# Running the node chunks four steps behind the edge groups in the second stage of a graph network kernel

## The diff under test

The nodes of step k become chunk k-4 (`BEHIND`); the edges stay where they were. So the first four steps hold edges alone, and four steps with nodes alone follow the last edges. Quads are counted by a new function, since steps no longer all have three. In SyncE's list the node load now comes after the load of the same blocks. The core of the diff:

```diff
+BEHIND = 4
+        def quads_before(k):
+            if not isinstance(k, int):
+                return 3 * k - 2 * BEHIND
+            return min(k, SB + 1) + 2 * min(max(k - BEHIND, 0), SB + 1)
+
         def quad_of(k, q):
-            return 3 * k + q
+            return quads_before(k) + q - (isinstance(k, int) and k > SB)
...
             def nodes_step(i, off, stores=True):
                 k, s = at(i, off)
                 if exists(k):
-
-                    reuse(sp, S["res"], quad_of(k - 4, 3))
-                    sp.dma_start(nin[off % 4][0:rows(k), :], nodes_of(table, k)).then_inc(node_in[off % 4], 16)
-
                     reuse(sp, chain[2]["sum"], k - 3)
                     w = tiles(k) * (tiles(k) + 1) // 2 * P
                     sp.dma_start(same[0][off % 4][:, 0:w], same_kept[bass.ds(k * P, P), 0:w]).then_inc(
                         same_in[off % 4], 16)
-                k = at(i, off - 4)[0]
+                k = at(i, off - BEHIND)[0]
+                if exists(k):
+
+                    if not isinstance(k, int) or k >= 4:
+                        sp.wait_ge(S["res"], quads_before(k + BEHIND - 3))
+                    sp.dma_start(nin[off % 4][0:rows(k), :], nodes_of(table, k)).then_inc(node_in[off % 4], 16)
+                k = at(i, off - BEHIND - 4)[0]
                 if exists(k) and stores and not (isinstance(k, int) and k < HELD):
                     sp.wait_ge(S["n_x1"], k + 1)
                     sp.dma_start(nodes_of(x1, k), x1n[off % 4][0:rows(k), :]).then_inc(x1_stored[off % 4], 16)
...
             def both_step(i, off, kept=False):
                 add_residual(i, off - 1, 0)
                 deviate("e_", i, off - 1)
                 add_sums("e_", i, off + 1)
-                add_sums("n_", i, off + 1)
+                add_sums("n_", i, off + 1 - BEHIND)
                 sum_squares("e_", i, off - 1)
                 add_residual(i, off - 1, 1)
                 add_residual(i, off - 1, 2)
-                deviate("n_", i, off - 1)
+                deviate("n_", i, off - 1 - BEHIND)
                 normalize("e_", i, off - 1)
                 message(i, off - 2)
-                sum_squares("n_", i, off - 1)
+                sum_squares("n_", i, off - 1 - BEHIND)
                 split_message(i, off - 2)
-                normalize("n_", i, off - 1, kept)
+                normalize("n_", i, off - 1 - BEHIND, kept)
```

More of the change, by code:

```diff
@@ L55, in build @@
     JF, CH = J * F, SB // 2
-    assert SB % 4 == 1 and HELD % 8 == 0 and SHARED % 4 == 0
+    assert SB % 4 == 1 and BEHIND == 4 and HELD % 8 == 0 and SHARED % 4 == 0
     ROW = 3 * F
@@ L255, in all_sums_landed, with in_step, quad, turned_before @@
                 eng.wait_ge(x_stored[s], 16 * ((SB - s) // 2 + 1))
+        def quads_before(k):
+            if not isinstance(k, int):
+                return 3 * k - 2 * BEHIND
+            return min(k, SB + 1) + 2 * min(max(k - BEHIND, 0), SB + 1)
         def quad_of(k, q):
-            return 3 * k + q
+            return quads_before(k) + q - (isinstance(k, int) and k > SB)
+        def in_step(k, q):
+            return exists(k) if q == 0 else exists(k - BEHIND)
+        def quad(i, off, q):
+            k = at(i, off)[0]
+            if not in_step(k, q):
+                return None
+            u = quad_of(k, q)
+            slot = u % 2 if isinstance(k, int) else (3 * off + q) % 2
+            if q == 0:
+                return u, slot, k, P, tiles(k)
+            return u, slot, k - BEHIND, rows(k - BEHIND), G
+        def turned_before(k, q):
+            if q == 1 and in_step(k, 0):
+                return quad_of(k, 1)
+            return quad_of(k - 1, 2) if in_step(k - 1, 1) else quads_before(k)
         @block.sync
@@ L376, in _ @@
                 nodes_step(0, n)
-            with sp.Fori(2, HELD // 4 + 1) as i:
+            with sp.Fori(2, (HELD + BEHIND) // 4 + 1) as i:
                 for n in range(4):
                     nodes_step(i, n, stores=False)
-            with sp.Fori(HELD // 4 + 1, SB // 4) as i:
+            with sp.Fori((HELD + BEHIND) // 4 + 1, SB // 4) as i:
                 for n in range(4):
                     nodes_step(i, n)
-            for k in range(SB // 4 * 4, SB + 5):
+            for k in range(SB // 4 * 4, SB + BEHIND + 5):
                 nodes_step(0, k)
@@ L480, in edges_step @@
                     pool.wait_ge(S["gidx"], k + 1)
-                    reuse(pool, S["res"], quad_of(k - 4, 1))
+                    if not isinstance(k, int) or k >= 4:
+                        pool.wait_ge(S["res"], quads_before(k - 4) + 1)
                 if exists(at(i, off - LAG)[0]):
@@ L591, in copy_turned @@
             def copy_turned(i, off, q):
-                k = at(i, off)[0]
-                if not exists(k):
+                if quad(i, off, q) is None:
                     return
-                u, v = quad_of(k, q), (3 * off + q) % 2
-                w = tiles(k) * P if q == 0 else G * rows(k)
+                u, v, k, n, count = quad(i, off, q)
                 act.wait_ge(S["turned"], u + 1)
                 reuse(act, S["hid"], u - 1)
-                nc.scalar.copy(xaT[v][:, 0:w], t_ps[q // 2][:, 0:w]).then_inc(S["turn_sb"], 1)
+                nc.scalar.copy(xaT[v][:, 0:count * n], t_ps[q // 2][:, 0:count * n]).then_inc(S["turn_sb"], 1)
             def relu(i, off, q):
-                k = at(i, off)[0]
-                if not exists(k):
+                if quad(i, off, q) is None:
                     return
-                u, v = quad_of(k, q), (3 * off + q) % 2
-                w = tiles(k) * P if q == 0 else G * rows(k)
+                u, v, k, n, count = quad(i, off, q)
                 act.wait_ge(S["hid"], u + 1)
                 reuse(act, S["y"], u - 2)
-                nc.scalar.activation(hT[q][:, 0:w], h_ps[v][:, 0:w], ACT.Relu,
+                nc.scalar.activation(hT[q][:, 0:count * n], h_ps[v][:, 0:count * n], ACT.Relu,
                                      bias=b1x[:, 0:1]).then_inc(S["hid_sb"], 1)
@@ L662, in both_step @@
                 relu(i, off, 1)
-                square("n_", i, off - 1)
+                square("n_", i, off - 1 - BEHIND)
                 copy_message(i, off - 3)
-                root("n_", i, off - 1)
+                root("n_", i, off - 1 - BEHIND)
                 stage_gidx(i, off + 3)
@@ L678, in _ @@
                     both_step(i, n)
-            for k in range(SB // 4 * 4 - 4, SB + 4):
+            for k in range(SB // 4 * 4 - 4, SB + BEHIND + 2):
                 both_step(0, k)
@@ L776, in turn @@
             def turn(i, off, q):
-                k = at(i, off)[0]
-                if not exists(k):
+                if quad(i, off, q) is None:
                     return
+                step = at(i, off)[0]
+                u, v, k, n, count = quad(i, off, q)
                 if q == 0:
                     pe.wait_ge(S["e_added"], k + 1)
-                    reuse(pe, S["turn_sb"], quad_of(k - 1, 2))
-                    n, rows_in, count = P, xg[off % 4], tiles(k)
+                    rows_in = xg[off % 4]
                 else:
                     pe.wait_ge(S["n_added"], k + 1)
[L786 to L790, removed]
+                    rows_in = nin[off % 4][:, (q - 1) * G * ROW:q * G * ROW]
+                if q < 2:
+                    reuse(pe, S["turn_sb"], turned_before(step, q))
+                else:
+                    reuse(pe, S["turn_sb"], quads_before(step))
+                    reuse(pe, S["x_turn_sb"], min(step - 1, SB + 1) if isinstance(step, int) else step - 1)
                 for c in range(count):
@@ L796, in hidden @@
             def hidden(i, off, q):
-                k = at(i, off)[0]
-                if not exists(k):
+                if quad(i, off, q) is None:
                     return
-                u, v = quad_of(k, q), (3 * off + q) % 2
-                w = tiles(k) * P if q == 0 else G * rows(k)
+                u, v, k, n, count = quad(i, off, q)
                 pe.wait_ge(S["turn_sb"], u + 1)
                 reuse(pe, S["hid_sb"], u - 1)
-                nc.tensor.matmul(h_ps[v][:, 0:w], w1[:, :], xaT[v][:, 0:w], start=True, stop=True).then_inc(S["hid"], 1)
+                nc.tensor.matmul(h_ps[v][:, 0:count * n], w1[:, :], xaT[v][:, 0:count * n],
+                                 start=True, stop=True).then_inc(S["hid"], 1)
             def project(i, off, q):
-                k = at(i, off)[0]
-                if not exists(k):
+                if quad(i, off, q) is None:
                     return
-                u, v = quad_of(k, q), (3 * off + q) % 2
-                n, count = (P, tiles(k)) if q == 0 else (rows(k), G)
+                u, v, k, n, count = quad(i, off, q)
                 pe.wait_ge(S["hid_sb"], u + 1)
@@ L851, in both_step @@
                     pe.wait_ge(S["e_x1"], k + 1)
-                    pe.wait_ge(S["turn_sb"], quad_of(min(k + 1, SB) if isinstance(k, int) else k + 1, 3))
```

(28 more changed lines are left out.)

## The computation

```python
# layer 0, per node
agg = zeros.at[src].add(edge_attr).at[dst].add(edge_attr)
x1 = layernorm(x + relu(concat([x, agg]) @ W1 + b1) @ W2 + b2)
# layer 1, per edge: x1 is taken at dst, messages are added up at src
q, k, v = heads(x1) @ Wq, heads(x1) @ Wk, heads(x1) @ Wv       # 4 heads of 16
alpha = (q[dst] * k[dst]).sum(-1) / 4 * (edge_weight * edge_weight_n2)
out = layernorm(x1 + segment_sum(alpha * v[dst], src))
```

## The kernel as it stood

| what | value |
|---|---|
| time, median of 3 runs | 3421.33 us (3419.84 to 3424.44) |
| the profiled execution | 3416.92 us, span 3415.2 us |
| busy: TensorE, VectorE, ScalarE, GpSimd | 46%, 52%, 22%, 73% |
| second stage | from the first gather at 1689.33 us to the last scatter at 3008.26 us |
| 1720 to 1790 us: GpSimd busy, instructions | 47.26 us, 37 |
| load of same blocks (320 KB), issue to landing | 3.2 us, median |
| store of x1 (256 KB), issue to landing | 3.5 us, median |
| load of a node chunk | 768 KB, 97 of them |

### Its profile

One profiled execution on the slowest core, in us unless ns is written; L12 is line 12 of the kernel. 1 busy time (PEld: TensorE's weight loads), 2 busy tenths in 40 slices (PEclk: granted clock), 3 DMA queues, 4 the chain that ended last, 5 costly groups with the idle time before them and its releaser, 6 DMA issues. The chain is left out here.

```text
span 3415.2 us, 48920 instructions
## 1 busy us (share of the span) xinstructions
PE 1582.8 (46%) x14858; PEld 1254.1 (37%) x14858; DVE 1764.8 (52%) x5119; ACT 752.0 (22%) x1866; POOL 2497.4 (73%) x1673
## 2 busy tenths in 40 slices
PE   1122333333333333333088888888787878700000
PEld 0122333333333333333066666666665656600000
DVE  1233544444444444444077667676767677734444
ACT  0000000000000000000054444444444444411111
POOL 0255688888888888888768888888888888754545
PEclk9555555555555555555599898899888889855555
DMA  9988865565555555565445445565556555434554
GB/s 208 199 159 159 191 114 100 89 114 97 106 100 98 105 100 108 95 113 80 84 114 129 120 123 124 136 151 144 145 138 150 139 148 141 106 94 152 192 195 175
DMA packets 607214, 446.95 MB, mean 131 GB/s; under 512 B 494722, under 2 KB 514402, under 8 KB 607178
## 3 DMA queue, kind: packets, MB, share of 16 engines
q1 hardware_dynamic: 411304, 343.85, 34.0%
q0 software_dynamic: 187664, 76.94, 22.5%
q10 hardware_dynamic: 8210, 25.75, 1.8%
HBM read 229.34 MB, written 217.04 MB: 131 GB/s over the span
## 5 line engine op out<-in xcount | busy, mean ns | idle before, releaser
L436 POOL DMA_INDIRECT table<-pays,targets x391 | 629.5, 1610 | 300.9 <-DMA table<-zeros 127.4
L436 POOL DMA_INDIRECT acc<-pays,targets x391 | 649.0, 1660 | 137.7 <-issue 121.7
L436 POOL DMA_INDIRECT table<-payd,targetd x391 | 607.9, 1555 | 146.1 <-issue 117.7
L473 POOL DMA_INDIRECT edge_rows<-table,gidx x391 | 402.6, 1030 | 133.9 <-issue 109.2
L749 PE MATMUL pair<-parts,sames 128*128 128x64 bf16 x5856 | 273.5, 217 | 357.4 <-issue 238.9
L749 PEld LDWEIGHTS pair<-parts,sames 128*128 128x128 bf16 x5856 | 248.6, 113 | 405.3 <-issue 393.7
L749 PE MATMUL pair<-parts,samed 128*128 128x64 bf16 x2928 | 171.7, 240 | 433.5 <-DVE samed L931 433.5
L804 PE MATMUL pair<-xaT,w 128*128 128x512 f32 x588 | 364.8, 706 | 0.0
L815 PE MATMUL pair<-w,hT 128*128 128x64 f32 x2350 | 340.5, 295 | 0.0
L815 PEld LDWEIGHTS pair<-w,hT 128*128 128x128 f32 x2350 | 335.5, 220 | 1.8 <-issue 0.5
L749 PEld LDWEIGHTS pair<-parts,samed 128*128 128x128 bf16 x2928 | 156.4, 130 | 448.7 <-DVE samed L931 448.7
(11 more groups left out here) (102 smaller groups left out, 3087.5 us busy)
## 6 DMA issues: line engine op xcount, KB each, us to landing
node_rows<-table SPq DMA_DIRECT2D x97, 768.0 KB
same_kept<-sames SPq DMA_DIRECT2D x97, 320.0 KB, 3.9
sames<-same_kept SPq DMA_DIRECT2D x97, 320.0 KB, 3.2
table<-zeros SPq DMA_DIRECT2D x2, 12672.0 KB, 61.7
table<-zeros SPq DMA_DIRECT2D x24, 1056.0 KB
acc<-zeros SPq DMA_DIRECT2D x22, 1152.0 KB, 6.3
node_out<-in_x SPq DMA_DIRECT2D x97, 256.0 KB
table<-node_out SPq DMA_DIRECT2D x97, 256.0 KB, 3.7
```

Source lines behind the costliest of these rows:

```text
L436: nc.gpsimd.indirect_dma_start(dest[:, :], bass.IndirectOffsetOnAxis(ap=target[c][off % 4][:, g:g + 1], axis=0), pay[c][off % 4][:, g * F: ...
L473: nc.gpsimd.indirect_dma_start(xg[off % 4][0:n, g * ROW:(g + 1) * ROW], None, table[:, :], bass.IndirectOffsetOnAxis(ap=gidx[off % 4][0:n, ...
```

## Measured

New time over old: 1.1804, so slower.

| | before | after |
|---|---|---|
| time, median | 3421.06 us (3419.84 to 3424.44, 4 runs) | 4038.09 us (4036.76 to 4042.63, 4 runs) |
| ratio to before, 95% interval | | 1.1804 [1.1784, 1.1825] |
| span of the profiled execution | 3415.2 us | 4036.4 us |
| last scatter of the second stage | 3008.26 us | 3625.96 us |

The kernel is 617 us slower. The second stage begins at the same time as before (first gather at 1689.09 us), and ends 617.7 us later; from there to the end of the span it takes 410.4 us, 406.9 before.

What follows compares the result with a forecast made beforehand. A closed loop through the gated node load was taken to bound the second stage: 20.0 us a step against 13.2, for 94 chunks +640 us, less perhaps 20 us at the ends, giving 4040 us, range 3850 to 4200.

Steps and rivals of the forecast that it cites:

- GpSimd set the pace before: Middle of the second stage: 425 descriptor instructions, 570.8 of 700 us busy, never waiting for data, 13.2 us a step.
- a closed loop: Second stage: node load waits for message sums, VectorE for its rows, TensorE for x1e, once a step; +640 us.
- The size of the loop: Second-stage step after the change: 0.7 us to issue, 5.2 landing, 3.7 to x1e, 10.4 to message sums; 20.0 us.
- The share of the clock: TensorE from x1e to the end of the message sums: 10.4 us at the lower clock it begins with after waiting.
- What the two ends give back: Second stage, edges alone at the start and nodes alone at the end: perhaps 20 us given back.
- The strongest case against the prediction: Second stage: rows land before VectorE needs them, GpSimd keeps setting 13.2 us, giving 3405 us; chance of faster 0.04.

## Afterwards

### Why the prediction was right, and where a term was mis-sized

**The main cause.** The change put the load of a node chunk behind SyncE's wait for the message sums of the same step in which VectorE needs the rows. That wait used to stand behind the load. With the nodes still four steps late but the load back in front of the wait, the kernel took 3406.82 us against 3414.15 us of the kernel before on the same chip; with the order alone changed in the kernel before, it took 4064.03 us. The 617 us are the order, and the shift that the change was about is worth some 7 us in its favour. Most of the loss is the wait and not the place in the queue: with the node load behind the wait but ahead of the same blocks, the kernel took 3901.25 us, still 487 us over the kernel before on that chip.

**That GpSimd set the pace before: held.** From 2000 to 2700 us, in the middle of the second stage, it issued 425 descriptor instructions, eight a step, with 0.30 us between any two of them, whatever they followed: 13.2 us a step. With the load in front again it was at 423, with the same gaps. Its two groups of instructions in the kernel before:

```profile
L436 POOL DMA_INDIRECT acc<-pays,targets x212 | 353.9, 1669 | 64.6 <-issue 64.6
L473 POOL DMA_INDIRECT edge_rows<-table,gidx x213 | 218.1, 1024 | 64.9 <-issue 58.8 <-DMA acc<-pays,targets 5.5 <-ACT gidx L589 0.6
```

**That a closed loop, gone round once a step, takes over: held.** Its stations are message sums, node load, landing, VectorE's addition and norm, x1e (the normed x1 of the edges), TensorE's products, next message sums. The trace after has VectorE waiting for the rows in each of 35 steps from 2000 to 2700 us, 348.2 us in all, and the chain of waits goes round exactly these points.

**The size of the loop: held, term by term.** The prediction had 0.7 us from the sums to the issue, 5.2 us of landing, 3.7 us to the end of x1e and 10.4 us back to the end of the sums, 20.0 us. By the timeline of the kernel after, the means over its 35 steps between 2000 and 2700 us are 0.8 us to the issue, 5.0 us from there to the addition, 3.7 us to the end of x1e and 10.2 us to the end of the sums. They add up to 19.7 us, as long as a step. The landing, the one term without a row of its own, was estimated from loads of 320 KB that took 3.2 us. Over the whole second stage it measured:

```profile
DMA to landing us min/median/max: 4.2/5.1/7.5
```

The page "DMA: Bandwidth & Descriptors" of the Trainium skill, section "Anatomy of one DMA — SWDGE (gpsimd) path", gives 2.0 us and bytes/436e3 for transfers issued by GpSimd; the estimate by it for 786,432 bytes is 3.8 us. The loads here, issued by SyncE beside other traffic, took 4.2 us at the least, so the measured median stands.

**The share of the clock: the term was right, but only as a whole.** The prediction took 10.4 us for TensorE's passage, from x1e to the end of the message sums, at the lower clock that TensorE begins with after a wait. It was read from one slow step of the kernel before, whose passages took 7.6 to 10.6 us, 8.9 on average. After the change they took 9.1 to 11.7 us, 10.2 on average: each of the 35 steps begins with four turns of 1.08 to 1.11 us behind a wait of 6.9 to 9.6 us, where most in the kernel before began with 0.63 us behind some 2 us. In one step the granted clock was 0.50 (1.2 GHz) from 2404.8 to 2411.0 us, behind a wait of 7.3 us, and 1.00 (2.4 GHz) from 2412.5 to 2416.5. So the difference between one slow and one quick passage, about 3 us, isn't what the clock costs on average. With TensorE kept busy through the wait by six added products a step the granted clock was 0.92 instead of 0.76 and the kernel took 3954.32 us, 84 us less. By the busy time per step, 12.1 us against 10.7 us before, the fall of the clock from 0.89 to 0.76 costs 1.4 us of the 6.4 us that a step grew by between 2000 and 2700 us. The rest is standing still: TensorE's wait for x1e went from 2.5 to 7.7 us a step.

**What the two ends give back: mis-sized.** The prediction subtracted "perhaps 20 us" for edges alone at the start and nodes alone at the end; with the load in front of the wait the shift saved 7.3 us between the medians. The start did give what the prediction saw there: GpSimd's waits for the index lists fell from four, together 19.8 us, to two of 2.01 and 2.42 us. The end took part of it back, which the prediction left out. These are the last rows of the second stage of the kernel with the load in front (start, duration, engine, line and tile, idle before):

```profile
2995.18 1.55 POOL L464 DMA_INDIRECT acc<-pays,targets  x1 [0.30 <-issue]
...
2997.03 0.69 DVE L1080 TENSOR_TENSOR node_out<-dev_n,rstd_n 84x512 f32<-84x512 f32 x1
2997.75 0.35 SPq L401 DMA_DIRECT2D x<-node_out  x1
3000.00 1.77 SPq L423 DMA_DIRECT2D node_rows<-acc  x4
```

The last node chunk is now finished after the last scatter has been issued, and the third stage's first load follows the scatter by 4.8 us where it followed by 3.2 us before (3008.26 to 3011.41); from the last gather to the last scatter it takes 57.3 us instead of 54.9. That leaves some 4 us between the profiles and the medians that are not accounted for. The mistake is small beside 617 us, but it shows that the closeness of 4040 to 4038.09 us is partly luck: the prediction put the loop at 640 us, and by the runs it cost 617 + 7 = 624 us if the shift gives the same 7 us there, so the two errors nearly cancel.

**The strongest case against the prediction** was that the rows land before VectorE comes to them, so that GpSimd goes on setting the pace, with 3405 us. The run with the load in front made that condition true and took 3406.82 us.

### What to carry to other kernels

When a loop's phases are shifted, look at each queue of transfers as a list of its own: for every load, find the last wait ahead of it in that list and the step that satisfies it, and compare it with the step that uses the data. A wait that was harmless behind a load costs a whole landing a step ahead of it, and an engine that works in order passes the delay on. The page "DMA: Bandwidth & Descriptors" of the Trainium skill says under "Rules for kernel authors" to issue a transfer early and wait on its semaphore late; in this case the same load with a step of lead cost nothing that shows, and without it a step grew by 6.4 us.

### What was not expected of the hardware

320 KB in front of a load of 768 KB in the same queue, instead of right behind it, delayed its landing by only 0.6 us (4.5 to 5.1 us, medians), where the load of the 320 KB itself takes 3.0 us from issue to landing in the kernel after. Behind the 768 KB the 320 KB took 4.9 us, 1.9 us more (medians, 2000 to 2700 us). The page "DMA: Bandwidth & Descriptors" of the Trainium skill, section "Anatomy of one DMA — SWDGE (gpsimd) path", puts down about 2.0 us of each transfer issued by GpSimd as fixed, most of it completion. If that holds for SyncE's loads too, a transfer in front adds less than its own time, and both delays agree with it; no run here takes the fixed part by itself.

TensorE's clock did not stay up in each step even with six products that nothing reads put into the wait for x1e. In one step of that kernel TensorE waited 2.5 us behind them, and its next four turns took 1.03 us; four later turns of the same shape took 0.64 us. The granted clock was 0.52 (mostly 1.2 GHz) from 2408.2 to 2411.5 us and 1.00 (2.4 GHz) from 2412.5 to 2417.0:

```profile
2408.22 1.03 PE L818 MATMUL pair<-ident,edge_rows 128*128 128x128 f32 x4 [2.52 <-DVE x1e L1085]
...
2416.78 0.64 PE L818 MATMUL pair<-ident,node_rows 128*128 128x128 f32 x4
```
